# Four-layer transformer block on one core: head mixing done on finished per-head matrices, and quantisation, sums and counts placed elsewhere

## The edit

The head products Wk_h Wq_h^T (and Wv_h Wo_h) are made first, one K=64 matmul of 128 columns for each head, 16 for keys and 16 for values, and the small ones for the memory rows; ACT copies them to SBUF. SP stores them to DRAM and loads them back so that eight groups of 16 partitions hold the 16 heads; one 128x128 block-diagonal matrix of `pre` or `post` (`spread_heads`) then mixes 512 columns in one matmul, five for each side; the results go through DRAM again, back to the layout of before. POOL's scaling falls away. The weights' quantisation on DVE is split into steps that stand between those of LN2; `gate_up(0)` and the hidden products of sequence 0 stand inside the quantisation of the fourth x sequence. `memory_values` is split, with its transposes and copy earlier; `take_sum` stands behind the maxima of the next head. ACT's third count reads the shifted scores `y` instead of the scores, tile 3 first. Some steps of LN3 stand elsewhere, and `ln3_bank[0]` is bH instead of bG. The expert weights are loaded after the first DRAM round trip.

```diff
 def mix_jobs():
 
-    return iter(range(10))
+    for i in range(2):
+        for lo in range(0, PAIRS, 512):
+            yield i, lo, min(PAIRS, lo + 512)
+    yield 2, 0, 2 * D
...
+        mixed = sb("mixed", [P, 2 * PAIRS])
+        turned_heads = [mixed[:, PAIRS * i:PAIRS * i + PAIRS] for i in range(2)]
+        per_head = [sb(f"per_head{i}", [P, H, HD]) for i in range(2)]
+        AT, G = per_head[0][:, :, 0:D], per_head[0][:, :, D:HD]
+        Bw, UmT = per_head[1][:, :, 0:D], per_head[1][:, :, D:HD]
+        um_turned = sb("um_turned", [P, H, MEM])
+        heads_store = [nc.dram_tensor(f"heads_store{i}", [P, H * HD], F32, kind="Internal").ap() for i in range(2)]
+        mixed_store = [nc.dram_tensor(f"mixed_store{i}", [P, PAIRS], F32, kind="Internal").ap() for i in range(2)]
...
+        ln3_bank = [bH[:, :], bF, bG, bI]
...
-            for key in ("w_small", "w_qk", "w_fp4", "w_vo", "w_moe"):
+            for key in ("w_small", "w_qk", "w_fp4", "w_vo", "w_mix"):
+                if key == "w_mix":
...
                 for dst, src in loads[key]:
                     sp.dma_start(dst, src).then_inc(sem(key), 16)
+            for i in range(2):
+                sp.wait_ge(sem("heads_copied"), 6 * i + 6)
+                sp.dma_start(heads_store[i], per_head[i][:, :, :].rearrange("p h n -> p (h n)")).then_inc(sem(f"heads_stored{i}"), 16)
+            for i in range(2):
+                sp.wait_ge(sem(f"heads_stored{i}"), 16)
+                for k in range(PART):
+                    rows = slice(H * k, H * k + H)
+                    sp.dma_start(turned_heads[i][rows, :].rearrange("p (s n) -> p s n", n=HD),
+                                 heads_store[i][rows, :].rearrange("s (h n) -> h s n", n=HD)).then_inc(sem(f"heads_turned{i}"), 16)
+            for dst, src in loads["w_moe"]:
+                sp.dma_start(dst, src).then_inc(sem("w_moe"), 16)
+            for i in range(2):
+                sp.wait_ge(sem("mix_copied"), 5 * i + 5)
+                sp.dma_start(mixed_store[i], turned_heads[i]).then_inc(sem(f"mix_stored{i}"), 16)
+                sp.wait_ge(sem(f"mix_stored{i}"), 16)
+                for k in range(PART):
+                    rows = slice(H * k, H * k + H)
+                    sp.dma_start(per_head[i][rows, :, :], mixed_store[i][rows, :].rearrange("h (s n) -> s h n", n=HD)).then_inc(sem(f"mix_back{i}"), 16)
...
+            def head_products(i):
+
+                pe.wait_ge(sem(("w_qk", "w_vo")[i]), LOADED[("w_qk", "w_vo")[i]])
+                left, right, kept = ((wk_s, wq_s, mk_s), (wv_s, wo_s, mv_s))[i]
+                for k in range(2):
+                    if i:
+                        pe.wait_ge(sem("heads_copied"), 6 if k == 0 else 2 * k + 2)
+                    for j in range(4):
+                        for half in range(2):
+                            rows = slice(DH * half, DH * half + DH)
+                            last = mm(octo[4 + 2 * half + k][:, j * D:j * D + D], left[rows, 4 * k + j, :], right[rows, 4 * k + j, :], start=True, stop=True)
+                            if j == 3:
+                                last.then_inc(sem(f"heads_done{half}"), 1)
+                pe.wait_ge(sem("heads_copied"), 6 * i + 2)
+                for c in range(C):
+                    for half in range(2):
+                        rows = slice(DH * half, DH * half + DH)
+                        last = mm(octo[4 + 2 * half][:, c * MEM:c * MEM + MEM], right[rows, c, :], kept[rows, c, :], start=True, stop=True)
+                        if c == C - 1:
+                            last.then_inc(sem(f"heads_done{half}"), 1)
 
             def mix(k=1):
 
                 for _ in range(k):
-                    j = next(jobs)
-                    pe.wait_ge(sem("mix_ready"), C * j + 1)
-                    if j:
-                        pe.wait_ge(sem("mix_copied"), j)
-                    for i in range(1 if j < 9 else 2):
-                        for c in range(C):
-                            pe.wait_ge(sem("mix_ready"), C * j + c + 1)
-                            if j < 8:
-                                last = mm(bH[:, :], (wk_s if j < 4 else wv_s)[:, c, :], mixed[:, c, :, :], start=c == 0, stop=c == C - 1)
-                            elif j == 8:
-                                last = mm(bH[:, 0:H * MEM], wq_s[:, c, :], mixed[:, c, 0:2, :], start=c == 0, stop=c == C - 1)
-                            else:
-                                last = mm(bH[:, i * P:i * P + P], mixed[:, c, i, :], wo_s[:, c, :], start=c == 0, stop=c == C - 1)
-                            if j < 9:
-                                last.then_inc(sem("mix_used"), 1)
-                    pe.drain().then_inc(sem("mix_done"), 1)
+                    j, (i, lo, hi) = next(jobs)
+                    pe.wait_ge(sem("mix_copied" if j else "w_mix"), j if j else LOADED["w_mix"])
+                    if i == 2:
+                        pe.wait_ge(sem("um_gathered"), 1)
+                        for a in range(2):
+                            last = nc.tensor.transpose(bI[:, a * P:a * P + P], um_turned[:, 8 * a:8 * a + 8, :], ident[:, :])
+                    else:
+                        if lo == 0:
+                            pe.wait_ge(sem(f"heads_turned{i}"), 16 * PART)
+                        last = mm(bH[:, 0:hi - lo], spread_heads[i][:, :], turned_heads[i][:, lo:hi], start=True, stop=True)
+                    last.then_inc(sem("mix_done"), 1)
...
-            mix(3)
+            head_products(0)
+            head_products(1)
+            pe.wait_ge(sem("heads_copied"), 12)
             for b in range(B):
                 pe.wait_ge(sem("scan_done"), b + 1)
                 if b == 3:
                     pe.wait_ge(sem("res_ready"), 1)
                 mm(octo[4 + b % 3], c_s[:, :], xc[:, b, :], start=True, stop=True).then_inc(sem("y_ssm"), 1)
 
...
+            means(1, range(B))
+            deviations(1)
+            for b in range(B):
+                pe.wait_ge(sem("ln_out"), B + b + 1)
+                for t in range(TT):
+                    last = nc.tensor.transpose(quad[b][:, t * P:t * P + P], xn[:, b, t * P:t * P + P], ident[:, :])
+                last.then_inc(sem("xt_done"), 1)
             pe.wait_ge(sem("wq4_ready"), 1)
-            pe.wait_ge(sem("ident_ready"), 1)
+            pe.wait_ge(sem("x_tok_ready"), B)
...
+            mix(2)
...
+            for b in range(B):
+                if b == 3:
+                    pe.wait_ge(sem("w4_copied"), 1)
+                    gate_up(0, range(TT))
+                pe.wait_ge(sem("xq_ready"), b + 1)
+                if b == 3:
+                    pe.wait_ge(sem("xqT_copied"), 1)
+                for t in range(TT):
+                    last = nc.tensor.transpose(octo[4 + b % 3][:, t * P:t * P + P], xc[:, b, t * P:t * P + P], ident[:, :])
+                last.then_inc(sem("xqT_done"), 1)
+                if b < 2:
+                    mix(2 - b)
...
-            def memory_values(b):
+            def turn_memory(b):
 
                 pe.wait_ge(sem("mem_ready"), H * (b + 1))
+                pe.wait_ge(sem("pt_copied"), H * (b + 1))
                 for i in range(2):
                     for t in range(TT):
                         last = nc.tensor.transpose(bFGI[:, i * T + t * P:i * T + t * P + P], mem_w[:, t, 8 * i:8 * i + 8, :], ident[:, :])
                 last.then_inc(sem("memT_done"), 1)
+
+            def memory_values(b):
+
                 pe.wait_ge(sem("memT_copied"), b + 1)
                 for i in range(2):
                     last = mm(bH[:, :], Um[:, i, :], memT[:, i, :], start=False, stop=i == 1)
                 last.then_inc(sem("att_done"), 1)
 
-            gate_up(0, range(TT))
...
-                if b < B - 1:
-                    mix(1)
+                if b < 2:
+                    mix(2)
...
-                    pe.wait_ge(sem("mix_copied"), 10)
+                    pe.wait_ge(sem("h_tok_done"), TT * B)
+                    mix(1)
+                    pe.wait_ge(sem("mix_copied"), 11)
+                    pe.wait_ge(sem("mix_back0"), 16 * PART)
                     pe.wait_ge(sem("ln_out"), 2 * B + 1)
                     pe.wait_ge(sem("res_ready"), B + b)
                     keys(0)
-                    pe.wait_ge(sem("h_tok_done"), TT * B)
                     scores(0)
                     keys(1)
                 down(b)
...
+                if g and g % H == 0:
+                    turn_memory(g // H - 1)
...
+            def head_copies(i):
+                for k in range(2):
+                    for half in range(2):
+                        act.wait_ge(sem(f"heads_done{half}"), 3 * i + k + 1)
+                        nc.scalar.activation(per_head[i][:, 8 * k + half:8 * k + 8:2, 0:D], octo[4 + 2 * half + k].rearrange("p (h d) -> p h d", h=4), cp).then_inc(sem("heads_copied"), 1)
+                for half in range(2):
+                    act.wait_ge(sem(f"heads_done{half}"), 3 * i + 3)
```

(179 more changed lines are left out.)

61 lines of the change are left out of this document (25 added, 36 removed).

## What the kernel has to compute

```python
x = x + ssm(layernorm(x))                       # u = x W_in + b; scan over time; y = h C + x D
x = x + ffn(layernorm(x))                       # q4(q4(silu(gate) * up) W_down), gate, up = q4(x) q4(W).T

# attention, on layernorm(x)
dots = einsum('bhid,bhjd->bhij', q, k) * d ** -0.5      # k, v with 16 memory rows in front
dots = einsum('bhij,hk->bkij', dots, pre_proj)          # pre_proj: 16 x 16
dots = where(causal, neg, dots)
vk = top_k(dots, 64)[0][..., -1:]
attn = softmax(where(dots < vk, neg, dots))
attn = einsum('bhij,hk->bkij', attn, post_proj)
out = einsum('bhij,bhjd->bhid', attn, v) @ Wo + bo

x = x + moe(layernorm(x))                       # 8 experts, top 2, and a shared expert
```

## The kernel as it stood

| | |
|---|---|
| time, median of 3 runs | 1097.38 us (1097.16 to 1098.39) |
| the profiled execution | 1097.65 us, span 1095.9 us |
| busy share of the span | PE 87%, DVE 80%, ACT 68%, POOL 51% |
| the chain that ended last, by engine | DVE 47%, PE 27%, issue 12%, ACT 8%, POOL 3% |
| mixing on PE (16 matmuls, line 239), one such piece in the chain at 133.36 us | 6.87 us |
| scaling of weights for it on POOL (line 1126), one | 1278 ns |
| last weight quantised, chain goes on with `y_ssm` sums | about 66.8 us |
| last hidden-layer quantisation (line 757) ends | 205.0 us |
| PE clock granted, 66.00 to 88.50 us and 250 to 865 us | 0.71 and 0.99 |

### Profiler output for the unedited kernel

The page is one execution under the profiler, slowest core; times in us unless marked ns, Lnnn a source line. Parts: engine busy times, 40 slices in busy tenths (PEclk is TensorE's granted clock), DMA queues, the critical chain, the costliest instruction groups (busy, mean ns, idle before and its releaser), DMA issues.

```text
span 1095.9 us, 16200 instructions
## 1 busy us (share of the span) xinstructions
PE 958.0 (87%) x4177; PEld 597.4 (55%) x4177; DVE 881.1 (80%) x2862; ACT 744.5 (68%) x1935; POOL 560.1 (51%) x1186
## 2 busy tenths in 40 slices
PE   8848697859899998998998989988999777999998
PEld 4224355436666666666666666655666565533433
DVE  5967677659999989999998999988999894354444
ACT  5023122289999998999998999977999793412221
POOL 5906562056767766767675676754766571000000
PEclk9968898889999999999999999988999899799999
DMA  7000000000000000000000000000000000000000
GB/s 236 1 0 1 1 1 0 1 1 2 1 2 1 2 2 1 2 1 1 2 2 1 2 2 2 1 1 1 2 1 2 1 2 1 1 0 11 10 10 10
DMA packets 5533, 8.81 MB, mean 8 GB/s; under 512 B 1632, under 2 KB 3232, under 8 KB 5280
## 3 DMA queue, kind: packets, MB, share of 16 engines
q1 hardware_dynamic: 5408, 7.51, 2.1%
HBM read 6.46 MB, written 1.05 MB: 7 GB/s over the span
## 4 chain that ended last, share of the span: by engine, by line
DVE 47%; PE 27%; issue 12%; ACT 8%; POOL 3%; POOLq 1%; DVEq 1%; ACTq 1%; PEldq 0%; PEld 0%; DMA 0%
DVE Ex L957 10%; DVE top L908 7%; DVE mixed L902 6%; DVE Sx L871 4%; DVE unread L889 3%; PE bA L506 2%; PE bBC L506 2%; DVE yk L980 2%; DVE away L896 2%; PE bBC L507 2%; PE bH L525 2%; PE bFGI L525 2%; PE bFGI L507 2%; PE bFGI L394 2%; ACT Ex L642 1%
## 5 line engine op out<-in xcount | busy, mean ns | idle before, releaser
L1177 POOL TENSOR_TENSOR mixed<-Sx,nthr 128x528 f32<-128x528 f32 (+3 forms) x256 | 185.5, 757 | 11.6 <-issue 11.6
L394 PEld LDWEIGHTS bFGI<-spread,Ex 128*128 128x128 f32 x1280 | 155.5, 199 | 64.3 <-POOL spread L1196 60.1
L408 PE MATMUL bH<-turned 128*128 128x512 f32 (+3 forms) x512 | 153.1, 442 | 36.0 <-ACT turned L650 35.6
L394 PE MATMUL bFGI<-spread,Ex 128*128 128x128 f32 x1280 | 165.2, 287 | 20.8 <-POOL spread L1196 20.0
L623 ACT ACTIVATE unread<-Sx,nthr 128x144 bf16<-128x144 f32 (+3 forms) x256 | 143.9, 563 | 24.8 <-POOL nthr L1158 20.9
L408 PEld LDWEIGHTS bH<-turned 128*128 128x128 f32 x512 | 92.0, 189 | 96.5 <-issue 76.1
L631 ACT ACTIVATE unread<-Sx,nthr 128x144 bf16<-128x144 f32 (+3 forms) x256 | 143.4, 566 | 0.0
L957 DVE SCALAR_TENSOR_TENSOR Ex<-mixed,yk,Ex 128x144 f32<-128x144 f32 (+3 forms) x256 | 138.8, 595 | 1.7 <-ACT Ex L642 1.0
L642 ACT ACTIVATE Ex<-Sx,nmax 128x144 f32<-128x144 f32 (+3 forms) x256 | 125.5, 563 | 0.0
L1196 POOL TENSOR_TENSOR spread<-ident,rinv 128x512 f32<-128x512 f32 x64 | 66.6, 1041 | 86.6 <-DVE rinv L960 86.6
L908 DVE MAX8 top<-mixed 128x8 f32<-128x528 f32 (+3 forms) x256 | 110.7, 492 | 0.0
(11 more groups left out here) (295 smaller groups left out, 1887.3 us busy)
## 6 DMA issues: line engine op xcount, KB each, us to landing
xr<-in_xT SPq DMA_DIRECT2D x4, 256.0 KB, 3.6
w_s<-in_w12T SPq DMA_DIRECT2D x1, 1024.0 KB, 6.5
outT<-xc SPq DMA_DIRECT2D x4, 256.0 KB, 2.0
wq_s<-in_WqT SPq DMA_DIRECT2D x1, 512.0 KB, 3.9
wk_s<-in_WkT SPq DMA_DIRECT2D x1, 512.0 KB, 4.3
wv_s<-in_WvT SPq DMA_DIRECT2D x1, 512.0 KB, 4.3
wo_s<-in_Wo SPq DMA_DIRECT2D x1, 512.0 KB, 4.8
w_s<-in_w3T SPq DMA_DIRECT2D x1, 512.0 KB, 6.7
```

What stands on the lines that cost most here:

```text
L394: last = mm(bFGI[:, k * P:k * P + P], Ex[g % 2][:, t, a:a + P], spread[:, t, :], start=True, stop=True)
L408: last = mm(bH[:, jt * P:T], u[:, jt, :], PT[:, at:at + n], start=h + jt == 0, stop=False)
L1177: Gp.tensor_tensor(y[ph][t], Sx[ph][:, t, 0:NT[t]], nthr[ph][1][:, t:t + 1].broadcast_to((P, NT[t])), ALU.add).then_inc(sem("y_ready"), 1)
```

## Expected

Up to the head loop DVE was taken to set the pace only partly, waiting for PE between its pieces, with its work unchanged. Gains 7 + 18 + 8 + 2 = 35 us took 1097.4 to 1062 us, range 1046 to 1076.

## On the chip

The changed kernel takes 1036.62 us (median of 4 runs, 1034.04 to 1038.29); the kernel before, run beside it, 1097.27 us.

What follows compares the result with a forecast made beforehand.

Steps and rivals of the forecast that it cites:

- 7 + 18 = 25 us: DVE idle filled ahead of the head loop: gain 7 us from 35.5 to 88.5 us, 18 from 88.5 to 200 us.
- 8 + 2 = 10 us: Head loop: 8 us from the 13.2 us of waits for sums, 2 us from earlier LN3 steps at its start.
- the 2 us: Start of the head loop: earlier LN3 steps shorten it, where one wait is 5.0 us, by 2 us.
- The count on shifted scores costs nothing: Head loop: the count starts before the last shift ends, but begins with the tile shifted first, so no cost.
- The way to a slower kernel: Each head's count waits for POOL's shift, 64 x 0.84 = 54 us, giving 1116 us; slower by over 0.2% had chance 0.03.

## Review

### Why the prediction was wrong

**The main cause.** The change took ten jobs of multiplications off POOL (96.1 us busy), and that made DVE's own instructions shorter. Ahead of the head loop DVE does the same work in 114.28 us instead of 150.42 us. In the quantisation of x a multiplication of two SBUF operands, 128x512, took 1.20 to 1.26 us on average over the four sequences with POOL multiplying beside it, 1.37 to 1.47 us where it was held up, and 0.69 us without. With multiplications of the same number and size put back on POOL in the changed kernel, as work that nobody waits for, the part ahead of the head loop got 26.8 us longer and the kernel took 1057.06 instead of 1036.62 us. With seven of POOL's ten jobs cut to four columns in the kernel before, all matmuls and waits kept, that part got 35.6 us shorter.

**The step that failed** is the sentence that the change takes no work from DVE and only fills its gaps. The forecast counted the idle time of DVE from 35.5 to 200 us, 41.9 us, and took the 122.6 us of busy time there as fixed. The busy time of DVE from there to the last hidden-layer quantisation fell by 28.8 us (36.8 to 24.2 us up to the first x reduction, 91.0 to 74.8 us behind it). Ahead of 35.5 us the forecast looked for no gain at all, and there the scans' part got 7.6 us shorter (35.2 to 27.6 us), 7.4 us of it busy time of DVE. That time had been stretched by POOL, which the rows of the kernel before showed as busy 21.8 and 30.4 us in the two stretches where DVE was busiest. The sign could be read before the change: in the quantisation of x the same multiplication took 1.37 us for the third sequence, at 117.0 us, and 0.69 us for the fourth, at 124.5 us, after POOL had stopped at 121.4 us:

```profile
117.04 1.37 DVE L757 TENSOR_TENSOR xc<-xc,qmax 128x512 f32<-128x512 f32 x1
...
124.50 0.69 DVE L757 TENSOR_TENSOR xc<-xc,qmax 128x512 f32<-128x512 f32 x1
```

**How the 55.0 us ahead of the loop divide.** The two runs with POOL's work added or cut give both orders of taking the parts away. POOL first: 35.6 us, then 19.4 us for PE's relief and the new order of steps (169.4 to 150.0 us). PE's relief and the order first: 28.2 us (205.0 to 176.8 us), then 26.8 us for POOL. So POOL's part is 27 to 36 us, the larger one in the first order and about half in the second, and the rest is 19 to 28 us. The first order may still put POOL's part too low, as 46.7 of POOL's 96.1 us were left in that run. By DVE's own time the 55.0 us are 36.1 us of busy time and 18.9 us of idle time.

**The idle time to be filled, forecast as 7 + 18 = 25 us, was somewhat too large.** In the changed kernel DVE's idle time fell by 5.16 us up to the first x reduction and by 13.47 us behind it, 18.6 us in all. With POOL's multiplications put back, which is the state that the forecast took as given, it fell by 8.8 and 13.3 us, 22.1 us, so this term was near:

```profile
36.70:74.00 37.30, 20.48 (x73) 10.89 (x71) 29.36 (x70) 11.79 (x29) 19.84 (x19) 0.73 0.91 159
74.00:176.80 102.80, 64.62 (x187) 34.87 (x187) 90.83 (x104) 27.12 (x54) 53.85 (x51) 0.77 0.27 46
```

Of this gain the reordering of the weights' quantisation and LN2 is small: with the old order put back the part ahead of the loop got 5.0 us longer and the kernel took 1038.85 us. The larger share is PE's relief: with six mixing jobs' matmuls put back (47.2 us of PE time) the kernel took 1072.51 us. That 35.9 us is more than the share of PE in the gain: in the kernel before with most of POOL's work cut, all of PE's mixing was still there in its old places, and the part took only 19.4 us more than in the changed kernel. How much of the 19 to 28 us is PE's in the old order was not measured alone.

**The head loop, 8 + 2 = 10 us, was right within about a microsecond.** The loop took 8.9 us less between its first and last head: 7.7 us at the three changes of sequence, where the wait for the sum (13.2 us in all) is gone and one of about 1.5 us for the count took its place at two of them, and 2.0 us in the first interval, where three LN3 steps of 0.69 us no longer stand, less some 0.8 us in other heads. The wait of 5.0 us that the forecast named for the 2 us did not shrink: it stands ahead of the first head, and in its place there is one of 5.1 us for ACT's count, so that this part gave only 0.3 us. Behind the loop 1.5 us were lost.

**The count on shifted scores costs nothing in the loop, as said.** The period of most heads stays at 9.9 to 10.4 us, and in the head looked at the count starts 0.42 us ahead of the last shift's end without a wait, because it takes the tiles in the order in which they are shifted. The way to a slower kernel did not come.

**What POOL reads decides which instructions suffer.** With POOL's multiplications put back, DVE's two-operand multiplications took 1.25 to 1.37 us; with as many fills on POOL instead, which read nothing, they took 0.69 us, while one-operand steps of 0.43 us went to 0.93 and 0.82 us. The reduction took 686 ns with POOL multiplying and without. The Trainium skill, SBUF — State Buffer, section "Who interferes with whom", says that a VectorE instruction with two SBUF inputs contends with a GpSimd instruction that reads SBUF but not with one that only writes, that VectorE's 2-port modes, which `tensor_scalar` can enter, contend with GpSimd, and that `tensor_reduce` on trn2 never does. The traces agree with the first and the last by these numbers. The one-operand steps fit the second, but no trace here shows the mode in which they ran.

### What to carry to other kernels

Before pricing the removal of work from GpSimd as free because nobody waits for it, look at what VectorE does at the same time: compare the duration of one and the same VectorE instruction while GpSimd is busy and while it is idle. If they differ, VectorE's busy time is not a fixed term of the sum. Price parts that hide each other by both orders of removal, as their single effects do not add up: here POOL's 26.8 us, the 37.2 us of six mixing jobs on PE and the order's 5.0 us, each put back alone, make 69 us of a gain of 55.0 us.

### What had not been expected of the hardware

- The scan of 512 columns (two SBUF operands) took 2.02 us on average beside POOL's multiplications and 1.22 us without, the multiply-add behind it 1.46 and 0.73 us.
- POOL is stretched too: its multiplication of 128x512 took 1.03 us at the shortest, 1.25 to 1.28 us on average and up to 2.42 us. Before the change PE waited 21.6 us for these multiplications.
- Fills on POOL, which read nothing, 53.4 us of them, still made the part ahead of the loop 12.1 us longer, and the kernel took 1044.89 instead of 1036.62 us.
- An fp32 matmul of 512 columns has two records in the trace: 96 matmuls gave 192 records of 620 ns. Records must not be counted as matmuls.
- The trips through DRAM, 1152 KB each way and two for keys and two for values, were hidden: POOL could copy what the last brought back at 133.0 us, and PE took that copy up at 143.3 us without a wait for it.
